# Maxima of the next batch moved into the error attention's entry, and routers that read unnormalised rows

### Which function is being tuned?

```python
# L0 attention, x: (4, 512, 128)
q, k, v = heads(x @ w_attn.T + b_attn), heads(x)
y_ar = softmax(causal(q @ k.T * scale)) @ v          # softmax attention
e = v[1:] - y_ar[:-1]                                # its error, one token on
qa = -leaky_relu(-q[1:] * scale, 0.02); ka = sigmoid(heads(x[:-1] @ w_k2.T + b_k2) * scale * 0.02)
y_ma = lower_triangular(qa @ ka.T) @ e               # "error attention"
out = (y_ar + y_ma) @ w_proj.T + 2 * b_proj

# mixture of experts, twice
xf = layernorm(x).reshape(2048, 128)
probs = softmax(xf @ Wr); eidx = argmax(probs); gate = probs[eidx]
rank = how many earlier tokens chose the same expert; kept if rank < 256
y[token] = gate * relu(xf[token] @ W1[eidx]) @ W2[eidx]

x = x + 0.5*ffn(ln(x)); x = x + attn(ln(x)); x = x + 0.5*ffn(ln(x)); x = x + 0.5*moe(ln(x))
x = x + linear_attn(ln(x)); x = x + 0.5*moe(ln(x))
```

### What was edited?

It has two parts. In the first attention, two of the last four tiles of the next batch's maxima are formed after the last answers and two after the last turning of answers; DVE reduces those two after the first mask of the error attention, joins all maxima there, and PE turns them in the loop's second step, into another bank. In the routers, the column means are taken off Wr once (`wr_mid`), so that the logits can be formed from rows that aren't normalised; the expert is chosen from these, and the logits are scaled by 1/sigma only for the exponential (`scaled_logits`). Normalising follows the choice. In `after_attention` a batch's router now runs in the same step on DVE and ACT, and in the next batch's `output` on PE. Some `stay_awake` counts change.

```diff
+MAX_BESIDE_LAST = [(1, 0, 0), (1, 1, 1), (1, 0, 0), (1, 0, 0), (0, 0, 0)]
+MAX_LEFT = [NS * NPAIR - 4, NS * NPAIR - 2, NS * NPAIR]
...
@@ ACT router_exp, max_t, attention, after_attention
-                act.wait_ge(s["lg_sub"], r + 1)
-                act.activation(r8[1][:], r8[0][:], ACT.Exp).then_inc(s["lg_exp"], 1)
+                act.wait_ge(s["lg_scaled"], r + 1)
+                act.activation(r8[1][:], r8[1][:], ACT.Exp).then_inc(s["lg_exp"], 1)
...
-                act.copy(mT, turn[1][0:H, :]).then_inc(s["max_t_evac"], 1)
+                act.copy(mT, accum[1][0:H, :]).then_inc(s["max_t_evac"], 1)
...
                 scores_out(b, 0)
+                scores_out(b, 1)
+                act.wait_ge(s["yar_mm"], b + 1)
+                act.copy(y_tmp[0][:], turn[1][:]).then_inc(s["yar_evac"], 1)
                 if b + 1 < B:
                     max_t(b + 1)
-                act.wait_ge(s["yar_mm"], b + 1)
-                act.copy(y_tmp[0][:], turn[1][:]).then_inc(s["yar_evac"], 1)
-                for t in range(1, NT):
+                for t in range(2, NT):
                     scores_out(b, t)
...
             def after_attention(b):
-                if b:
-                    turned_full(B + b - 1, turn[0], xnT[(b - 1) % 2][:])
                 if b + 1 < B:
                     gelu(B + b + 1)
+                turned_full(B + b, turn[1], xnT[b % 2][:])
                 if b + 2 < B:
                     turned_high(B + b + 2)
-                if b:
-                    router_exp(b - 1)
-                    if b + 2 < B:
-                        ready(ACT.Gelu)
+                router_exp(b)
+                if b + 2 < B:
+                    ready(ACT.Gelu)
...
@@ DVE scaled_logits, attention, after_attention, exits
+            def scaled_logits(r, norm):
+
+                dve.wait_ge(s["rstd"], norm + 1)
+                dve.tensor_tensor(r8[1][:], r8[0][:], rstd[r % B % 2][:].unsqueeze(2).broadcast_to([P, NT, E]),
+                                  ALU.mult).then_inc(s["lg_scaled"], 1)
...
-                    max_of_tiles(b + 1)
...
+                    if t == 0 and b + 1 < B:
+                        maxima(b + 1, MAX_LEFT[1], MAX_LEFT[2])
                     if t < NT - 1:
                         dve.wait_ge(s["kv_mm"], (NT - 1) * b + t + 1)
                         dve.tensor_tensor(kv[:, t, :], turn[0][:, 0:D], const("same_head"), ALU.mult).then_inc(s["kv_evac"], 1)
+                    if t == 0 and b + 1 < B:
+                        max_of_tiles(b + 1)
...
-                moments(norm_second(B + b), old, b % 2)
-                if b:
-                    choose(b - 1, accum[1])
-                normalise(norm_second(B + b), old, rows_out[0][b], b % 2)
+                n = norm_second(B + b)
+                moments(n, old, b % 2)
+                choose(b, accum[1])
+                normalise(n, old, rows_out[0][b], b % 2)
+                scaled_logits(b, n)
                 if b + 2 < B:
                     low(B + b + 2)
-                if b:
-                    place(b - 1, b - 1, accum[1], slot_all[:, NT * (b - 1):NT * b])
+                place(b, b, accum[1], slot_all[:, NT * b:NT * (b + 1)])
...
+            dve.scalar_tensor_tensor(out=wr_sb[:], in0=turn[1][:, 0:E], scalar=-1.0 / D, in1=wr_sb[:],
+                                     op0=ALU.mult, op1=ALU.add).then_inc(s["wr_mid"], 1)
...
             leave(B - 1)
+            choose(2 * B - 1, turn[1])
             normalise_exit(B - 1)
-            choose(2 * B - 1, turn[1])
+            scaled_logits(2 * B - 1, norm_of_exit(B - 1))
             place_exit(B - 1)
...
@@ PE attention, error attention, after_attention, entries of the experts, exits
+                if ahead:
+                    max_scores(b + 1, MAX_LEFT[0], MAX_LEFT[1])
                 ma_scores(b, 0)
                 turn_answers(b, NS - 1)
                 if ahead:
-                    max_turn(b + 1)
-                pe.wait_ge(s["y_norm"], NS * b + NS)
-                if ahead:
-                    pe.wait_ge(s["max_t_evac"], b + 2)
-                turn_tiles(turn[1], y_ar).then_inc(s["yar_mm"], 1)
+                    max_scores(b + 1, MAX_LEFT[1], MAX_LEFT[2])
...
+                    if t == 0:
+                        if ahead:
+                            pe.wait_ge(s["smax_red"], (NM + NT) * (b + 1) + MAX_LEFT[2] - 1)
+                        pe.wait_ge(s["y_norm"], NS * b + NS)
+                        turn_tiles(turn[1], y_ar).then_inc(s["yar_mm"], 1)
+                    elif t == 1 and ahead:
+                        max_turn(b + 1)
                     ma_answers(b, t)
...
                 def route(i):
-                    if i == 1:
-                        if b + 1 < B:
-                            turned_first_read(f + 1)
-                        turn_second(f - 1, rows_out[0][b - 1])
-                    elif i == 2:
+                    if i == 0:
...
                         logits(b - 1, f - 1, accum[1], xnT[(b - 1) % 2])
+                    elif i == 2:
+                        ranks(b - 1, accum[1])
 
                 output(f, route if b else None)
                 if b + 1 < B:
                     hidden(f + 1)
+                else:
+                    stay_awake(4, pair[1][:, 0])
+                pe.wait_ge(s["ffn_x"], f + 1)
+                turn_tiles(turn[1], rows_out[0][b][:, :, OLD:RW]).then_inc(s["x2_mm"], 1)
                 if b + 2 < B:
                     turn_first(f + 2, xn_third[b + 2])
-                if b == B - 1:
-                    stay_awake(13, pair[1][:, 0])
-                if b:
-                    ranks(b - 1, accum[1])
...
-            stay_awake(4, pair[1][:, 0])
-            turn_second(2 * B - 1, rows_out[0][B - 1])
...
+            stay_awake(8, pair[1][:, 0])
             pe.wait_ge(s["rank_j"], B)
-            stay_awake(32, pair[1][:, 0])
+            stay_awake(24, pair[1][:, 0])
+            pe.wait_ge(s["scattered"], 16 * NT * B)
+            stay_awake(14, pair[1][:, 0])
             experts(0)
...
-                turn_norm(norm_of_exit(b), rows_out[1][b])
+                turn_tiles(turn[1], rows_out[1][b][:, :, OLD:RW]).then_inc(s["x2_mm"], 1)
...
-            stay_awake(27, pair[0][:, 0])
+            stay_awake(4, pair[0][:, 0])
             turn_exit(B - 1)
...
+            stay_awake(8, pair[0][:, 0])
             pe.wait_ge(s["rank_j"], 2 * B)
-            stay_awake(32, pair[1][:, 0])
+            stay_awake(24, pair[1][:, 0])
+            for left in sent[1]:
+                pe.wait_ge(left, 16 * NT * B // 2)
+            stay_awake(14, pair[1][:, 0])
             experts(1)
```

More of the change, by code:

```diff
@@ L97 @@
 max_t_evac st_mm exp_done late_zero pv_mm y_evac y_t rcp y_norm err err_pad ma_mm ma_masked ma_copied ma_zeroed
-kv_mm kv_evac ym_mm yar_mm yar_evac y_sum proj_mm attn_base attn_x lg_mm lg_max lg_sub lg_exp
+kv_mm kv_evac ym_mm yar_mm yar_evac y_sum proj_mm attn_base attn_x wr_sum wr_mid lg_mm lg_max lg_sub lg_scaled lg_exp
 top_cand top_max top_onehot top_sum top_rcp rank_mm rank_a rank_b rank_c rank_d rank_e rank_f rank_g
@@ L743, in _ @@
             add_bias(norm_first(2 * B - 1), B - 1, 0, s["ffn_base"])
-            for b in range(2):
+            rsqrt(norm_second(B), 0)
+            for b in range(1, B):
+                scatter(0, b - 1, 0, 2)
                 rsqrt(norm_second(B + b), b % 2)
[L746 to L751, removed]
+                scatter(0, b - 1, 2, NT)
+            scatter(0, B - 1)
             pool.wait_ge(s["rank_b"], 2 * B)
@@ L960, in _ @@
                 after_attention(b)
-            turned_full(2 * B - 1, turn[0], xnT[(B - 1) % 2][:])
-            router_exp(B - 1)
             act.wait_ge(s["scattered"], 16 * NT * B)
@@ L1119, in choose @@
                 dve.tensor_tensor(onehot_bf[:], r8[2][:], top, ALU.is_equal).then_inc(s["top_onehot"], 1)
-                dve.tensor_tensor(r8[3][:], r8[2][:], top, ALU.is_equal)
+                dve.tensor_tensor(r8[3][:], r8[2][:], top, ALU.is_equal).then_inc(s["top_onehot"], 1)
             def place(r, b, bank, places):
@@ L1125, in place @@
                 total = bank[:, NT * E:NT * E + E]
+                dve.wait_ge(s["top_onehot"], 2 * r + 2)
+                dve.tensor_tensor(r8[5][:].rearrange("p t e -> p (t e)"), r8[3][:].rearrange("p t e -> p (t e)"),
+                                  const("slot_base"), ALU.mult).then_inc(s["rank_c"], 1)
+                dve.tensor_scalar(rows_out[r // B][b][:, :, ID], spare[:], float(-NTOK), None, ALU.add)
+                dve.wait_ge(s["rank_c"], 2 * r + 1)
+                dve.tensor_reduce(r1[5][:], r8[5][:], AX.X, ALU.add).then_inc(s["rank_d"], 1)
+                dve.wait_ge(s["lg_exp"], r + 1)
+                dve.tensor_reduce(r1[2][:], r8[1][:], AX.X, ALU.add).then_inc(s["top_sum"], 1)
+                dve.wait_ge(s["top_sum"], r + 1)
+                dve.reciprocal(r1[3][:], r1[2][:]).then_inc(s["top_rcp"], 1)
                 dve.wait_ge(s["rank_mm"], r + 1)
```

(30 more changed lines are left out.)

### Where does the old version spend its time?

The page is one execution under the profiler, slowest core; times in us unless marked ns, Lnnn a source line. Parts: engine busy times, 40 slices in busy tenths (PEclk is TensorE's granted clock), DMA queues, the critical chain, the costliest instruction groups (busy, mean ns, idle before and its releaser), DMA issues.

```text
span 611.2 us, 10402 instructions
## 1 busy us (share of the span) xinstructions
PE 501.7 (82%) x3827; PEld 321.1 (53%) x3827; DVE 340.9 (56%) x912; ACT 214.8 (35%) x298; POOL 243.7 (40%) x292
## 2 busy tenths in 40 slices
PE   0787776899999999989888978947887797898893
PEld 0564432444644654464467735943455575653692
DVE  4653586477487757752235651315697888842131
ACT  0446232554456455448644501202231311100120
POOL 5576365133342433336412465552221130332153
PEclk9996798899999999999999989998998999977997
DMA  8306989564156225405699322312857272111220
GB/s 258 154 22 198 314 249 294 153 187 123 34 133 186 63 62 157 121 17 154 156 155 261 112 96 86 105 38 76 237 160 192 68 223 80 54 52 36 87 64 10
DMA packets 73730, 79.86 MB, mean 131 GB/s; under 512 B 11010, under 2 KB 50563, under 8 KB 73424
## 3 DMA queue, kind: packets, MB, share of 16 engines
q1 hardware_dynamic: 70824, 73.15, 42.6%
q0 software_dynamic: 2560, 5.58, 2.6%
q10 hardware_dynamic: 296, 0.47, 0.2%
HBM read 44.07 MB, written 35.72 MB: 131 GB/s over the span
## 4 chain that ended last, share of the span: by engine, by line
PE 55%; DVE 18%; POOL 7%; issue 6%; ACT 6%; DMA 5%; SPq 2%; POOLq 0%; DVEq 0%; ACTq 0%
PE ps_pair L1514 18%; PE ps_accum L1514 16%; PE ps_max_pair L1514 15%; POOL sb_rstd L592 2%; DVE sb_work L1409 2%; DVE sb_stats L1070 2%; DVE sb_mpart L1173 2%; SPq L366 1%; PE ps_turn L1522 1%; POOL xe_scr L612 1%; PE ps_turn L1695 1%; PE ps_max_pair L1522 1%; DMA sb_cols<-in_bias_cols 1%; DMA sb_expert_rows<-xe_scr 1%; DVE sb_y_tmp L1079 1%
## 5 line engine op out<-in xcount | busy, mean ns | idle before, releaser
L1173 DVE TENSOR_REDUCE sb_mpart<-ps_max_pair 128x4 f32<-128x512 f32 x132 | 88.0, 688 | 41.2 <-PE ps_max_pair L1514 40.8
L909 ACT ACTIVATE sb_work<-ps_pair 128x1024 f32<-128x1024 f32 x80 | 81.1, 1025 | 61.5 <-PE ps_pair L1514 60.7
L1514 PE MATMUL ps_max_pair<-sb_ring,sb_m_sets 128*128 128x512 f32 x146 | 64.7, 471 | 8.9 <-DVE sb_mpart L1173 5.4
L669 POOL TENSOR_SCALAR_AFFINE_SELECT sb_work<-sb_work 128x512 f32<-128x512 f32 (+1 forms) x48 | 37.8, 790 | 65.7 <-ACT sb_work L909 65.7
L1514 PE MATMUL ps_pair<-sb_ring,sb_xsets 128*128 128x512 f32 x160 | 57.4, 445 | 3.5 <-ACT sb_work L909 1.4
L1514 PE MATMUL ps_pair<-sb_ident_bf,sb_ones_bf 128*128 128x512 bf16 x185 | 49.1, 421 | 12.3 <-DMA sb_x<-y_scr 8.0
L1514 PE MATMUL ps_accum<-sb_work,sb_v_aug 128*32 128x128 f32 (+3 forms) x768 | 57.9, 400 | 1.1 <-POOL sb_work L669 1.1
L1514 PEld LDWEIGHTS ps_max_pair<-sb_ring,sb_m_sets 128*128 128x128 f32 x146 | 27.0, 192 | 45.5 <-DVE sb_mpart L1173 28.1
L1409 DVE TENSOR_TENSOR sb_work<-ps_pair,sb_cst 128x1024 f32<-128x1024 f32 x32 | 37.5, 1213 | 2.5 <-PE ps_pair L1514 2.5
L1514 PEld LDWEIGHTS ps_pair<-sb_ident_bf,sb_ones_bf 128*128 128x128 bf16 x185 | 19.5, 108 | 35.5 <-issue 10.2
L612 POOL DMA_INDIRECT xe_scr<-sb_exit_rows,sb_slot_all x16 | 15.9, 996 | 54.5 <-DVE sb_slot_all L1154 50.8
(11 more groups left out here) (251 smaller groups left out, 981.2 us busy)
## 6 DMA issues: line engine op xcount, KB each, us to landing
sb_ka_stk<-mk_scr SPq DMA_DIRECT2D x16, 512.0 KB
sb_expert_rows<-xe_scr SPq DMA_DIRECT2D x16, 258.0 KB, 2.8
sb_m_sets<-q_scr SPq DMA_DIRECT2D x16, 256.0 KB
xe_scr<-sb_cst SPq DMA_DIRECT2D x4, 1024.0 KB, 13.0
sb_mw<-in_mw SPq DMA_DIRECT2D x16, 256.0 KB, 5.7
sb_xsets<-k_scr SPq DMA_DIRECT2D x15, 256.0 KB
q_scr<-sb_qs SPq DMA_DIRECT2D x12, 256.0 KB, 3.8
k_scr<-sb_ks SPq DMA_DIRECT2D x12, 256.0 KB, 4.0
```

Source lines behind the costliest of these rows:

```text
L669: pool.affine_select(weights, weights, [[0, weights.shape[1]], [0, HL], [1, P]], ALU.is_ge, 0.0, base=0, channel_multiplier=-1).then_inc(s ...
L909: act.activation(unit_slots(i), pair[u % 2][:], ACT.Exp, scale=SCALE).then_inc(s["exp_done"], 1)
L1173: dve.tensor_reduce(mpart[:, m // NPAIR, m % NPAIR, :], max_banks[m % 2][:].rearrange("p (h k) -> p h k", h=HL), AX.X, ALU.max).then_inc(s ...
L1514: return pe.matmul(dst, lhsT, rhs, start=start, stop=stop, skip_group_check=True)
```

### How long did it take before?

| what | value |
|---|---|
| time, median of 3 (lowest, highest) | 610.33 us (607.28, 616.01) |
| the profiled execution: its time, its span | 613.04 us, 611.2 us |
| busy over the span: PE, DVE, ACT, POOL | 82%, 56%, 35%, 40% |
| chain that ended last, by engine | PE 55%, DVE 18%, POOL 7%, issue 6%, ACT 6%, DMA 5% |
| 145 to 155 us (entry of the first error attention): PE busy, DVE busy, clock | 8.96 us, 8.41 us, 1.00 |
| 155 to 167 us (the rest of it): PE busy, DVE busy, clock | 10.92 us, 5.11 us, 1.00 |
| 312 to 348 us (second feed-forward blocks): PE, DVE and ACT busy, clock | 30.27 us, 20.36 us, 18.12 us, 1.00 |
| 358 to 373 us (into the first mixture): PE busy, clock | 10.39 us, 0.89 |
| 556 to 569 us (into the second mixture): PE busy, clock | 10.15 us, 0.74 |

### What was predicted before the run?

Where the change acts, the kernel was taken as bound by serial hand-overs at two router tails and each error attention's entry. Savings of 3 + 3.5 + 1.5 - 2 - 0.5 = 5.5 us gave 604.8 us, range 598 to 611 us.

### What happened to the run time?

Run time went down by 1.4%.

| | kernel before | kernel after |
|---|---|---|
| median (lowest to highest) | 609.67 us (607.28 to 616.01) | 602.70 us (599.88 to 605.69) |
| ratio of after to before | | 0.9862, 95% interval 0.9817 to 0.9906 |
| the profiled execution's span | 611.2 us | 600.9 us |

The ratio is worth 8.4 us of 609.67, between 5.7 and 11.2 us; the medians themselves lie 7.0 us apart. The spans of the two profiled executions differ by 10.3 us, which is more than the kernels do.

A forecast was written before the change was run, and what follows sets the result against it.

The forecast's parts named there:

- the attention's entry: Start of each error attention: PE's waits for DVE's maxima and a copy shrink; net 0.5 us saved in each of three batches, 1.5 us.
- First router tail: Last batch's router before the first mixture: 4.4 us leave the path, normalising and scaling return behind the choice; 3 us saved.
- Last exit: Router before the second mixture: 5.83 us of fillers shrink to about 1 us, 1.3 us come back; 3.5 us saved.
- The ring in the feed-forward blocks: Second feed-forward blocks: router work shares them with the next batch, one more table-switch pair delays the next gelu; 2 us lost.
- The 14 fillers behind the scatter: Before the experts: fillers last 3.0 us at full clock, about as long as expert rows take to land; 0.5 us lost.
- the two tails: The router waits before the first and second mixtures, each alone on the path: 3 us and 3.5 us saved.

### Why was the prediction right in its total, and wrong at the attention's entry?

Predicted were 604.8 us, with 598 to 611 us; measured were 602.7 us. The saving was forecast as 5.5 us and measured as 8.4 us, between 5.7 and 11.2 us, so it was sized somewhat low. The main cause of the gain is that in the last batch ahead of each mixture the router no longer waits for 1/sigma and for normalising. With that wait put back into the changed kernel in both places, and the fillers ahead of it lengthened to cover it, it took 610.6 us beside 611.4 us of the kernel before. With the routers and fillers changed alone it took 604.0 us beside 611.4 us and, in a second comparison, 602.2 us beside 612.3 us, with the attention's part left as it was. With the fillers alone changed it took 610.2 us beside 611.4 us, no difference clear of noise.

**First router tail (the last batch ahead of the first mixture), predicted 3 us less.** Right. From the residual sum to the slots it went from 11.38 to 7.85 us, 3.5 us less: 4.4 us of moments, 1/sigma and normalising went off the path, and 1.25 us of normalising came back behind the choice, of which the new order of the placing makes up a part (from the turning to the slots 6.28 us became 7.11 us). The prediction didn't see that the saving needed GpSimd free as well. In the kernel before, the batch before's four scatters, started from 358.25 us on, held the last batch's first one until 363.31 us, so slots that came 3 us earlier would have won little behind that queue; in the kernel after it is gone, as that batch's router runs a step earlier. This is read from the two traces; no run took the wait off and kept the old order.

**Last exit (the last batch ahead of the second mixture), where 27 fillers covered the wait, predicted 3.5 us less.** Right in mechanism and nearly in size: from the last projection to the experts 24.54 us became 20.40 us, 4.1 us less. Part of it is no merit of the routers: the 27 fillers ended 0.95 us after the normalised rows were there (552.17 against 551.22 us). With only the fillers changed, to 22 there, the turning came 0.8 us earlier.

**The attention's entry (the last maxima of the next batch reduced and joined after the first mask of the error attention), predicted 1.5 us less over three batches.** This step failed, in sign as measured. With that part alone in the kernel before, it took 613.3 us beside 611.4 us, 0.4 to 3.4 us longer. The prediction saw that DVE's maxima would stand ahead of the second mask, and counted it too low. In batch 0 the first mask came 1.17 us earlier, and by the fourth 1.09 us was given back, since the second mask had to wait for two reductions (1.28 us) and the joining (0.55 us) with no slack left on DVE. In every profile with the maxima moved, the first mask to the fourth takes 8.04 to 8.08 us in these three batches, and 6.99 to 7.01 us in every one without. The last batch, which has no maxima to move, got 0.56 us longer (35.11 to 35.67 us), as the turning of the softmax answers now stands between two of its steps. So the profiles show a change near zero: from batch 1 on the attention takes 146.1 to 146.4 us with this part, leaving out one profile whose clock dipped to 0.62 in it, and 145.9 to 146.5 us without. Where the measured loss comes from isn't shown.

**The ring in the feed-forward blocks (a batch's router beside the next batch's block, with one more pair of table loads ahead of a gelu), predicted 2 us more.** The term was too large. From the attention's end to the last residual sum it took 40.06 us, before 39.62 us, so 0.44 us more. The trace points to the order of ScalarE's instructions: the table load for the exponential is issued ahead of the wait and runs inside it (load at 333.43 us, exponential at 337.06 us), so only the load back is met. Both loads of a pair, at 335.92 and 337.46 us, were on the chain of waits before. No run took this term apart from the rest. The Trainium skill, "ScalarE: Activation LUTs", section "What ACT_TABLE_LOAD costs", puts a switch at about 1.28 us of load and 1.38 us of drain. The load agrees with this trace (1.28 us); the drain doesn't show, as in the kernel before a load from 335.92 to 337.20 us starts 0.02 us after the instruction ahead of it and is followed by its exponential at 337.21 us, and the measurement decides.

**The 14 fillers behind the scatter, charged with 0.5 us.** About right: in the kernel after they cost 0.2 us at each mixture (3.93 and 4.00 us from the start of these fillers to the experts; 3.77 and 3.81 us before, from the start of the load of the experts' rows, and both starts follow the scatter). But this rests on the clock, and in part on luck. In the profile of the kernel before with only the fillers changed, they took 4.88 and 4.87 us in place of 3.20 and 3.18, at a mean clock of 0.67 and 0.66, and 1.7 us were lost at each mixture. PE had been idle for 2.61 and 2.08 us ahead of them, in the kernel after for 2.14 and 2.15 us, so this idle time doesn't tell the two cases apart.

The durations agree with the Trainium skill, "TensorE: Matmul & The Clock Gate", section "Wait — 56ns, not 53.3ns?", which gives 426.7 ns for a matmul of 512 columns at 1.2 GHz and 215.7 ns at 2.4 GHz: 27 such fillers took 5.83 us here, 0.216 us each, and 14 in 4.88 us, 0.349 us each, lie between the two.

The two misses pulled opposite ways, and that their sum came out nearly right is luck: the predicted terms of the entry and of the ring add up to 0.5 us of loss, and from batch 1 on the profile shows 0.21 + 0.44 = 0.65 us. So the total was carried by the two tails, 6.5 us predicted and 7.6 us in the profile for the two stretches that hold them.

### What carries over to other kernels?

When a scale doesn't change which element is largest, take it off the path to the choice: let the matmul read unscaled rows, put the mean's part into the weights, and apply the scale where the value is first needed; it pays where the chain stands alone, at the last batch ahead of a barrier (7.6 us here in two places), and only as far as the next engine, here GpSimd with the scatters of the batch before, is free by then. Moving work from an engine that is waited for into a later stage gives little if that stage hands over through the same engine at every step: look at the next wait for it, not at its busy share (VectorE was busy for 5.11 of 12 us in the stage that took up the maxima). Fillers put on the path right before real work must be counted at both clock levels.

### What was not expected of the hardware?

- The same 14 filler matmuls behind a scatter took 3.18 to 3.20 us in the kernel after and 4.87 to 4.88 us in two variants (with the fillers alone changed, at both mixtures; with normalising put back ahead of the choice, at the second). PE had been idle for 2.61, 2.08 and 2.13 us ahead of the slow ones and for 2.14 and 2.15 us in the kernel after, so the length of the idle time just ahead doesn't foretell the clock.
- A granted clock of 0.90 over 17.2 us was met in the middle of the feed-forward blocks, in code that ran at 1.00 in other executions; it cost 1.4 us. It was met with the maxima alone moved and, once, with the routers alone changed. Such dips and the time ahead of batch 1 (161.5 to 165.0 us over eight profiles) are why the two profiled spans differ by more than the medians, and why single stretches were compared here and not spans.
